# B and C of a group from one accumulation group of matmuls, transposes of y in banks 6, 5, 7, and the next projection issued before the product of B and C

**Profile.** The page is one execution under the profiler, slowest core; times in us unless marked ns, Lnnn a source line. Parts: engine busy times, 40 slices in busy tenths (PEclk is TensorE's granted clock), DMA queues, the critical chain, the costliest instruction groups (busy, mean ns, idle before and its releaser), DMA issues.

```text
span 1432.7 us, 34454 instructions
## 1 busy us (share of the span) xinstructions
PE 1309.4 (91%) x11551; PEld 1104.0 (77%) x11551; DVE 951.6 (66%) x2323; ACT 874.1 (61%) x1610; POOL 714.9 (50%) x848
## 2 busy tenths in 40 slices
PE   5986899999999999999778899999969999999996
PEld 5974677777777777777656677778859999999995
DVE  3865878888888889888645777444435555545553
ACT  2312578888888888887545444555535565556553
POOL 5002567777777777777400655000035566566653
PEclk9998999999999999999879999999989999999998
DMA  8975213333333332221223222323323232233330
GB/s 200 250 200 157 74 43 105 108 117 121 121 119 108 119 109 76 78 83 67 92 79 98 79 80 80 105 79 104 92 65 87 85 86 84 80 90 89 85 92 21
DMA packets 110133, 143.52 MB, mean 100 GB/s; under 512 B 11554, under 2 KB 89229, under 8 KB 109878
## 3 DMA queue, kind: packets, MB, share of 16 engines
q1 hardware_dynamic: 96936, 109.60, 25.4%
q0 software_dynamic: 12992, 32.28, 8.4%
q10 hardware_dynamic: 80, 0.00, 0.0%
HBM read 95.11 MB, written 48.45 MB: 100 GB/s over the span
## 4 chain that ended last, share of the span: by engine, by line
PE 55%; DVE 16%; issue 9%; DMA 7%; ACT 6%; POOL 4%; SPq 1%; DVEq 0%; POOLq 0%; ACTq 0%
PE ps L1863 12%; PE ps L1814 8%; PE ps L1661 4%; PE ps L1883 4%; PE ps L1884 4%; PE ps L1885 4%; PE ps L1683 3%; DVE arena L1242 3%; DMA arena<-in_L_ffn_W_dram 2%; PE ps L1695 2%; PE ps L1827 2%; PE ps L1829 2%; PE ps L1828 2%; PE ps L1665 2%; POOL arena L834 2%
## 5 line engine op out<-in xcount | busy, mean ns | idle before, releaser
L1551 DVE SCALAR_TENSOR_TENSOR arena<-arena,g_scale 128x512 f16<-128x512 f32 x159 | 119.2, 750 | 135.5 <-ACT arena L1024 135.5
L843 POOL DMA_INDIRECT arena<-ffn_rows,arena x106 | 109.5, 1033 | 190.3 <-issue 190.0
L1021 ACT ACTIVATE arena<-ps,inv_h 128x512 f32<-128x512 f32 x159 | 107.3, 675 | 156.2 <-PE ps L1863 156.2
L1863 PE MATMUL ps<-arena,w_all 128*128 128x256 f16 x1590 | 186.1, 275 | 2.0 <-DVE arena L1561 2.0
L1511 DVE SCALAR_TENSOR_TENSOR arena<-arena,g_scale 128x768 f16<-128x768 f32 (+1 forms) x90 | 92.0, 1031 | 133.6 <-ACT arena L1011 133.6
L1008 ACT ACTIVATE arena<-ps,inv_h 128x768 f32<-128x768 f32 (+1 forms) x90 | 79.9, 888 | 152.9 <-PE ps L1814 152.9
L1863 PEld LDWEIGHTS ps<-arena,w_all 128*128 x1590 | 154.9, 98 | 22.7 <-issue 2.5
L1814 PE MATMUL ps<-arena,w_all 128*128 128x384 f16 (+1 forms) x900 | 159.4, 330 | 12.5 <-DMA arena<-n_cols 12.5
L851 POOL DMA_INDIRECT out_dram<-arena x106 | 107.5, 1014 | 125.9 <-DVE arena L1567 107.6
L1883 PE MATMUL ps<-w_all,arena 128*128 x636 | 156.5, 246 | 1.0 <-DVE arena L1567 1.0
L1884 PE MATMUL ps<-w_all,arena 128*128 x636 | 156.5, 246 | 0.0
(11 more groups left out here) (288 smaller groups left out, 3333.1 us busy)
## 6 DMA issues: line engine op xcount, KB each, us to landing
ffn_rows<-arena SPq DMA_DIRECT2D x30, 576.0 KB, 3.6
arena<-in_txt_dram SPq DMA_DIRECT2D x128, 96.0 KB
arena<-in_L_ffn_W_dram SPq DMA_DIRECT2D x18, 576.0 KB, 5.9
w_all<-in_x_dram SPq DMA_DIRECT2D x16, 588.0 KB
n_cols<-arena SPq DMA_DIRECT2D x30, 288.0 KB, 3.2
arena<-n_cols SPq DMA_DIRECT2D x30, 288.0 KB, 3.2
ffn_rows<-arena SPq DMA_DIRECT2D x29, 289.5 KB, 2.7
arena<-ffn_rows SPq DMA_DIRECT2D x29, 288.0 KB, 2.9
```

The source lines that it names most:

```text
L1551: dve.scalar_tensor_tensor(g_lo[t.par][:, cs, :], g32[i].rearrange("p (c t) -> p c t", c=2), g_scale[:, 0:1], g_hi[t.par][:, cs, :], ALU.m ...
L1863: last = nc.tensor.matmul(o, W[0:n, bass.ds(e, 1), c * P:(c + 1) * P], r, start=m == 0, stop=m == 4)
```

**Timings so far.**

- median of three runs: 1431.34 us
- the profiled execution, its own time: 1434.4 us
- its span in the profile: 1432.7 us
- busy over the span: PE 1309.4 us (91%), DVE 951.6 us (66%), ACT 874.1 us (61%), POOL 714.9 us (50%)
- chain that ended last, by engine: PE 55%, DVE 16%, issue 9%, DMA 7%, ACT 6%, POOL 4%
- the group loop, 140 to 490 us: PE 329.06 us busy of 350.00, DVE 305.05, ACT 285.86, POOL 248.48; granted clock 0.98

**Reference program.**

```python
zxbcdt = x_t @ W_in                       # 192 -> 384 (z) + 384 (x) + 64 (B) + 64 (C) + 6 (dt)
xBC = silu(xBC * w_last + conv_b)
dt = softplus(dt + dt_bias); dA = exp(dt * A)
h = h * dA + (dt * x) outer Bm            # per head
y = einsum('bhpn,bn->bhp', h, Cm) + D * x
y = y * silu(z)
y = y * rsqrt(mean(y * y) + EPS) * norm_w
out = y @ W_out
```

**Change tried.** B and C of a group come from five matmuls with 128 output rows (B in rows 0 to 63, C in rows 64 to 127) in one bank, in place of ten with 64 output rows in two banks. The tanh of them is one operation of 128x384 in place of 64x768. The silu is two operations of 64x384, the first of which brings C from partitions 64 to 127 down to 0 to 63. The transposes of y go to banks 6, 5, 7, with the waits on `t2_ev` and `silu_done` that this asks for. Part 0 of the next group's projection is issued after the second transpose of y, ahead of G and of the third transpose.

```diff
-        BC = [ar.take(2 * GT * P, D_STATE).rearrange("p (a t) -> p a t", a=2) for _ in range(2)]
-        Bs, Cs = [[b[:, a] for b in BC] for a in range(2)]
+        BC = [ar.take(2 * GT * P).rearrange("p (a t) -> p a t", a=2) for _ in range(2)]
+        Bs, Cs = [[b[0:D_STATE, a] for b in BC] for a in range(2)]
...
-        T2_BANK = (6, 4, 5)
+        T2_BANK = (6, 5, 7)
...
-                        act.activation(BC[par], ps[0:D_STATE, b:b + 2, 0:384], ACT.Tanh, scale=inv_in[0:D_STATE, 0:1]).then_inc(th_done, 1)
+                        act.activation(BC[par][:, 0], ps[:, b, 0:384], ACT.Tanh, scale=inv_in[:, 0:1]).then_inc(th_done, 1)
...
-                    n = P if q < 3 else D_STATE
-                    dst = zx[par][:, q] if q < 3 else BC[par]
-                    dve.scalar_tensor_tensor(dst, dst, 1.0, ps[0:n, b:b + 2, 0:384], ALU.add, ALU.mult).then_inc(silu_done, 1)
+                    if q < 3:
+                        dst = zx[par][:, q]
+                        dve.scalar_tensor_tensor(dst, dst, 1.0, ps[:, b:b + 2, 0:384], ALU.add, ALU.mult).then_inc(silu_done, 1)
+                    else:
+                        dve.scalar_tensor_tensor(Cs[par], BC[par][D_STATE:P, 0], 1.0, ps[D_STATE:P, b, 0:384], ALU.add, ALU.mult)
+                        dve.scalar_tensor_tensor(Bs[par], Bs[par], 1.0, ps[0:D_STATE, b, 0:384], ALU.add, ALU.mult).then_inc(silu_done, 1)
...
                     if q == 1:
-                        at_least(pe, t2_ev, 3 * (group.n - 1))
+                        at_least(pe, t2_ev, 3 * (group.n - 1) - 1)
...
-                            for i in range(2):
-                                c0 = PROJ + i * D_STATE
-                                last = nc.tensor.matmul(ps[0:D_STATE, b + i, 0:384], W[0:n, c0:c0 + D_STATE], T[0:n].rearrange("p k t -> p (k t)"),
-                                                        start=m == 0, stop=m == 4)
+                            last = nc.tensor.matmul(ps[:, b, 0:384], W[0:n, PROJ:IN_W], T[0:n].rearrange("p k t -> p (k t)"),
+                                                    start=m == 0, stop=m == 4)
...
                     at_least(pe, y2_done, 3 * prv.n + max(k + 1, 2))
-                    if k == 1 and valid(group):
-                        at_least(pe, silu_done, 4 * (group.n + 1))
...
                 turn_y(0)
                 turn_y(1)
+                if valid(p3) and valid(nxt):
+                    at_least(pe, lg_read, p3.n + 1)
+                if isinstance(group.n, int) and group.n == 1:
+                    pe.wait_ge(sc_b, 2)
+                if isinstance(group.n, int) and group.n == 2:
+                    pe.wait_ge(sc_v, SC_ROUTER + 1)
+                proj(nxt, 0)
                 if valid(group):
...
                     last.then_inc(G_mm, 1)
                 turn_y(2)
-                if valid(p3) and valid(nxt):
-                    at_least(pe, lg_read, p3.n + 1)
-                if isinstance(group.n, int) and group.n == 1:
-                    pe.wait_ge(sc_b, 2)
-                if isinstance(group.n, int) and group.n == 2:
-                    pe.wait_ge(sc_v, SC_ROUTER + 1)
-                proj(nxt, 0)
```

**Outcome.** New time over old: 1.0043, so close to no change.

With the change the kernel takes 1438.71 us (median of 8 runs, 1436.25 to 1441.92), against 1432.72 us (1430.17 to 1435.02) for the kernel before in the same number of runs: the ratio is 1.0043, with a 95% interval of 1.003 to 1.0056. It is slower, by some 6 us.

What follows compares the result with a forecast made beforehand. TensorE was taken as nearest to a bound in the group loop, with VectorE setting the pace once it gave way. Of 24 plus 6 us saved, six tenths, 18 us, came through: 1413 us, range 1403 to 1426 us.

Steps and rivals of the forecast that it cites:

- at full granted clock: Group loop, two windows of the kernel before: TensorE busy 95 to 97% of the time at full clock, nearest to a bound.
- the sum: TensorE over 30 groups: 24 us less matmul work for B and C plus 6 us less waiting, 30 us.
- The 0.8 us of the merge: B and C on TensorE: ten matmuls take 1.6 us, five take 0.8 us; 24 us over 30 groups.
- The waits that were to go: TensorE's waits before the transpose of y (0.53 us) and part 1 (0.37 us), counted as 0.2 us a group, 6 us.
- The six tenths that were let through: Group loop: of TensorE's 30 us, 18 us were expected to come through, 0.6 us a group.
- That VectorE would set the pace there: Group loop: once TensorE gives way, VectorE's order, with expert weight conversion in every second group of most of it, sets the pace.
- The silu in two operations: Silu of B and C: two half-column operations replace one of 0.94 us, adding some 0.1 us, while the tanh halves.
- The way to slower that was named: G behind part 0, 1.6 us later: VectorE waits 0.8 us a group, loop loses up to 0.2 us a group, 1437 us.

**Why the prediction was wrong.**

The forecast was 1413 us, faster by 18 us. The kernel became 6 us slower.

**The main cause: the granted clock of TensorE.** With the change, the clock fell to half four times in the group loop, for 10.2 us each, where between 200 and 690 us it had been 1.00 before. A pair of groups with such a fall took 41.4 us and not 36.9 us, 18 us in all. With 24 idle matmuls added in every second group, just ahead of TensorE's wait for GpSimd, the falls were gone and the kernel took 1422.6 us, 16 us less than with the change alone, though TensorE had more to do. What the falls cost is shown by this; what brings each of them on is known only in part.

**The step that failed** was to take the full clock of two windows of the kernel before as given ("at full granted clock"): a change of the clock had no term in the sum and was not among the ways to slower, and idle time of TensorE was priced at its own length. The sum said how much work and waiting would go, and not where the idle time left over would stand. It stood in one place. In the groups in which VectorE converts expert weights, TensorE waits for VectorE's decays and GpSimd's products ahead of the transposes of the router's input, and this wait grew from 0.70 to 1.65 us. It was the new order that gathered it there: with the old order put back and the merged matmuls kept it was 0.82 us, and the kernel took 1428.1 us. The new order without the merge was not run. A sign was on record: the granted clock over 140 to 490 us was 0.98 before and not 1.00, because it had fallen twice, for 7 us each, at waits of 3.21 and 3.09 us in the first groups. Mean busy time gave no warning. In the profiled execution with the old order put back, TensorE was busy 91% of 240 to 540 us without one fall, and with the change 92 to 94%, with four.

**The 0.8 us of the merge** was sized rightly at full clock (five matmuls 0.16 us apart for ten), but at the low clock the five were 0.32 us apart. In groups with conversion all that the change removes made a group 0.37 us shorter, and even that needed no merge: the kernel before, with nothing but one product moved ahead of the same wait, took 36.8 us for such a pair, against 36.9 us with the change at full clock.

**The waits that were to go** did go: the transpose of y no longer stood 0.53 us for the silu, nor part 1 of the projection 0.37 us for ScalarE. Where weights are converted the time turned up again in the wait for GpSimd.

**The six tenths that were let through**, 18 us, were too much even without the clock. Between groups 3 and 29 the kernel with the 24 idle matmuls, at full clock, won 10.9 us on the kernel before. A pair with conversion fell from 37.66 to 36.92 us, 0.37 us a group in place of 0.6 us; a pair without fell from 36.55 to 35.43 us, 0.56 us a group. With conversion VectorE and the chain behind it set the pace: from its mask of G to the transposes that wait for GpSimd it took 9.24 us before and 9.23 us after, and the pair took 36.92 us in three kernels in which TensorE's idle time stood in different places (with the change at full clock, with the idle matmuls ahead of the wait, with the old order put back). That VectorE would set the pace there was right; that it would do so by making one long wait was not seen.

**The silu in two operations** took 1.10 us for 0.94 us, 0.16 us a group where 0.1 us was expected.

**The way to slower that was named**, VectorE waiting 0.8 us a group for G behind part 0, at a loss of 0.2 us a group, did not come about: with the old order put back the pairs with conversion took 36.92 us, the same as with the new order at full clock. From 200 us on VectorE waited for G four times, 1.4 to 1.8 us each, all in groups with a fall. That the 1437 us of this way lie near the 1438.7 us measured is chance, and the direction that had been given a chance of 0.05 came about by another way than the one named.

A word on size: the profiled executions also differ by 3 to 9 us outside the group loop (from group 29 to the end 741.7 us before, 738.9 us after, 733.0 us with the old order put back), where the code of all kernels is the same. TensorE's waits for columns from memory make up a part (12.5, 12.5 and 10.1 us); the rest was not followed. Medians of different kernels were therefore not set against each other to less than a few us, and the account of the clock rests on the groups.

**What to carry to other kernels.**

When TensorE is at 95% and is given less work, ask where the idle time will gather. If it gathers at a wait that another engine's chain ends, check the granted clock there before counting the gain, and put work that is ready ahead of that wait: moving one product ahead of it gave 1419.4 us where the change alone gave 1438.7 us. Make the same move in the kernel before as well, to see what the change itself is worth: there it gave 1423.4 us, so that 4 us are left to the change, less than the intervals of the two runs can tell apart (0.9909 to 0.9942 and 0.9923 to 0.9962). A mean clock of 0.90 over 100 us may be two falls of 10 us, and one of 0.98 a single fall of 3.4 us, so look in windows of a few us.

**What the runs showed of the hardware.**

The clock can fall behind an idle stretch of 1.65 us: the matmuls began again at 326.30 us, and from 327.4 us on the clock was at half, for 10.2 us, through a stretch in which TensorE was never idle. It fell behind shorter ones too, then for 3.4 us: behind waits of 1.38, 1.16 and 1.29 us in the changed kernel with one product moved ahead (three of nine waits of 1.15 to 1.38 us), and behind one of 1.10 us in the kernel before with the same move (one of four). The Trainium skill, in "TensorE: Matmul & The Clock Gate", section "A second HAM failure mode: psum-queue depth-cycling", says of another kernel that short idle times between groups of matmuls, if they come often, make the clock go back and forth between its two levels; by that rule this kernel, with 0.5 to 1.7 us of waiting at one place in every group, is a candidate, and the trace agrees that it fell to 0.50 and rose again four times, though in most groups it did not.

The same wait does not always bring it down. At 326.30 and at 367.71 us TensorE had waited 1.65 us after the same 8.15 us of work in 9.80 us, and only the first was followed by a fall. In the kernel after, four of nine such waits were (from 250 us on), in its near copy with idle matmuls in groups 4 to 7 four of eight, and with 1.34 us of extra matmuls directly behind the wait none of nine. The length of the wait is thus not the whole condition. Nor is the mean busy share: in one execution the clock held from 200 to 570 us with 91% of busy time in shorter waits. Beyond that the runs leave open what decides between one wait and the next; the groups of the kernel with extra matmuls behind the wait were also longer, 38.3 us for a pair, so whether the extra work or the changed spacing kept the clock up was not separated.
